# A selective-scan and attention block on eight cores: TensorE's order of work within a round of the stage behind the scans

### What does this kernel compute?

```python
x = x + _L0_conv_ref(_gn(x), ...)     # conv, four scans, then:
    y = y0 + y1.reshape(b, d, w, h).transpose(0, 1, 3, 2).reshape(b, d, L)   # both orders, d = 192
    y = (y - mu) * lax.rsqrt(var + 1e-05) * out_norm_w + out_norm_b
    y = y * jax.nn.silu(z)
    return y @ out_proj_w.T
t = _to_tokens(x)
t = t + _L1_attn_ref(_ln_t(t), ...)   # linear attention, y = (q k^T) v without softmax
t = t + _L1_ffn_ref(_ln_t(t), ...)    # quantised feed-forward
```

### What was edited?

In each round the block of transposes of the normalised y moves from the first place in TensorE's program to the last, behind the out-projection, the transposes to tokens and the Gram product. Its waits move with it. Nothing else differs.

```diff
             for i in range(NCH + LAST):
-                if chunk(i - 1):
-                    e = i - 1
-                    pe.wait_ge(yn_done, e + 1)
-                    need(pe, aff_done, CT * e)
-                    for t in range(CT):
-                        for j in range(4):
-                            last = nc.tensor.transpose(pnorm[:, t, j * 128:(j + 1) * 128],
-                                                       yn[:, e % 2, j, t * HALF:(t + 1) * HALF], keep["ident"][:, :])
-                    last.then_inc(norm_mm, 1)
                 if chunk(i - 4):
                     e = i - 4
                     pe.wait_ge(gate_done, e + 1)
...
                         last = nc.tensor.matmul(pgram[:, 0:C + 1], xh[:, e % 2, j, :], xh[:, e % 2, j, :],
                                                 start=(e == 0 and j == 0), stop=(e == NCH - 1 and j == 3))
                     last.then_inc(gram_mm, 1)
+                if chunk(i - 1):
+                    e = i - 1
+                    pe.wait_ge(yn_done, e + 1)
+                    need(pe, aff_done, CT * e)
+                    for t in range(CT):
+                        for j in range(4):
+                            last = nc.tensor.transpose(pnorm[:, t, j * 128:(j + 1) * 128],
+                                                       yn[:, e % 2, j, t * HALF:(t + 1) * HALF], keep["ident"][:, :])
+                    last.then_inc(norm_mm, 1)
```

### Where does the old version spend its time?

One profiled execution on the slowest core, in us unless ns is written; L12 is line 12 of the kernel. 1 busy time (PEld: TensorE's weight loads), 2 busy tenths in 40 slices (PEclk: granted clock), 3 DMA queues, 4 the chain that ended last, 5 costly groups with the idle time before them and its releaser, 6 DMA issues. The chain is left out here.

```text
span 1387.1 us, 39393 instructions; the slowest of 8 cores (1375.2 to 1387.1 us)
## 1 busy us (share of the span) xinstructions
PE 990.1 (71%) x16926; PEld 740.7 (53%) x16926; DVE 1118.0 (81%) x991; ACT 958.6 (69%) x1375; POOL 1045.0 (75%) x372
## 2 busy tenths in 40 slices
PE   5984027786887777687777877787787877565675
PEld 2331026675776666565666656566666656323364
DVE  3870059999999999999999999999899999225677
ACT  2447028797888888797888879788888879331124
POOL 0000059999999999999999999999999999024204
PEclk9998568999999999999999999999998999765766
DMA  3129976656547474756667675767757650570001
GB/s 70 45 61 296 264 172 149 151 117 141 133 108 156 119 166 106 160 121 134 142 122 157 141 159 140 176 130 151 154 116 159 140 126 13 109 149 0 1 1 46
DMA packets 140692, 173.41 MB, mean 125 GB/s; under 512 B 98694, under 2 KB 108646, under 8 KB 139238
## 3 DMA queue, kind: packets, MB, share of 16 engines
q1 hardware_dynamic: 139654, 160.41, 52.0%
q10 hardware_dynamic: 864, 10.49, 2.4%
HBM read 135.71 MB, written 35.13 MB: 123 GB/s over the span
## 5 line engine op out<-in xcount | busy, mean ns | idle before, releaser
L680 POOL TENSOR_TENSOR u<-dtx,reps 128x2048 f32<-128x2048 f32 x192 | 878.2, 4619 | 11.8 <-DMA reps<-rows 11.8
L728 DVE TENSOR_TENSOR_SCAN arena<-dA,state,u 128x1024 f32<-128x1024 f32 x288 | 657.0, 2332 | 34.5 <-POOL u L680 30.2
L810 PE MATMUL pT<-ident,arena 128*128 128x128 f32 x3072 | 480.9, 304 | 150.3 <-ACT hT L759 80.4
L753 ACT ACTIVATE dA<-dt,Aneg 128x1024 f32<-128x1024 f32 x384 | 431.3, 1123 | 180.3 <-DVE arena L728 148.5
L810 PEld LDWEIGHTS pT<-ident,arena 128*128 128x128 f32 x3072 | 404.2, 197 | 216.8 <-ACT hT L759 108.6
L759 ACT ACTIVATE hT<-pT 128x512 f32<-128x512 f32 x768 | 417.2, 594 | 29.1 <-PE pT L810 27.9
L823 PE MATMUL ybank<-hT,arena 128*32 128x64 f32 x12288 | 281.3, 228 | 130.2 <-ACT hT L759 105.1
L823 PEld LDWEIGHTS ybank<-hT,arena 128*32 128x32 f32 x12288 | 202.9, 113 | 199.4 <-ACT hT L759 138.0
L728 DVE TENSOR_TENSOR_SCAN arena<-dA,u 128x1024 f32<-128x1024 f32 x96 | 214.1, 2272 | 62.9 <-POOL u L680 58.8
L669 POOL TENSOR_TENSOR dtx<-dt,x 128x1024 f32<-128x1024 f32 x48 | 116.0, 2417 | 171.9 <-DMA x<-xs 171.9
L710 DVE TENSOR_TENSOR arena<-pmask,ccol 128x512 f32<-128x512 f32 x128 | 80.7, 671 | 0.0
(11 more groups left out here) (138 smaller groups left out, 595.8 us busy)
## 6 DMA issues: line engine op xcount, KB each, us to landing
reps<-rows SPq DMA_DIRECT2D x256, 256.0 KB, 8.1
dt<-dts SPq DMA_DIRECT2D x96, 256.0 KB, 4.7
x<-xs SPq DMA_DIRECT2D x96, 256.0 KB, 4.8
ytok<-yout SPq DMA_DIRECT2D x192, 64.0 KB, 3.5
dts<-arena ACTq DMA_DIRECT2D x4, 2048.0 KB, 28.7
yprev<-ytok SPq DMA_DIRECT2D x96, 64.0 KB, 3.6
xs<-p_by_rows SPq DMA_DIRECT2D x8, 384.0 KB, 3.0
xs<-arena SPq DMA_DIRECT2D x2, 1536.0 KB, 12.9
```

The costliest lines, as they stand in the source:

```text
L680: nc.gpsimd.tensor_tensor(u[:, P % UP, :, :], dtx2[:, X % 2, :].unsqueeze(1).broadcast_to([128, 2, SEG]), reps[:, rep_slot(step, j), :, :] ...
L728: nc.vector.tensor_tensor_scan(h[:, G % HQ, np, turn], dA[:, U % 2, turn], u[:, U // 2 % UP, U % 2, turn], state[:, col:col + 1] if step % ...
L753: nc.scalar.activation(dA[:, U % 2, :], dt2[:, X % DT_RING, :], ACT.Exp, scale=keep["Aneg"][:, col:col + 1]).then_inc(exp_done, 1)
L810: last = nc.tensor.transpose(pT[:, n % 2, m * 128:(m + 1) * 128], quad[:, 4 * b + m:NP * SEG:TB], keep["ident"][:, :])
```

### How long did it take before?

| | before |
|---|---|
| time, median of 3 runs | 1392.88 us (1389.25 to 1393.37) |
| profiled execution, its own time | 1388.92 us |
| its span, slowest core (all cores: 1375.2 to 1387.1) | 1387.1 us |
| PE busy | 990.1 us (71%) |
| DVE busy | 1118.0 us (81%) |
| ACT busy | 958.6 us (69%) |
| POOL busy | 1045.0 us (75%) |
| PE, DVE, ACT, POOL busy from 1250 to 1320 us | 41.40, 42.31, 11.68, 20.27 us |

### Did it help?

Change in run time: -1.6%.

| | before | after |
|---|---|---|
| time, median of 4 runs each | 1391.22 us | 1368.65 us (1368.37 to 1370.66) |
| ratio, 95% interval | | 0.9836 (0.9821 to 0.9851) |
| span of the profiled execution, slowest core | 1387.1 us | 1366.8 us |
| the stage, median of the 8 cores | 87.15 us | 64.75 us |
| the residual's waits, median of the 8 cores | 26.05 us | 1.9 us |

A forecast was written before the change was run, and what follows sets the result against it. TensorE and VectorE take turns; overlapped, the longer of their rounds, VectorE's 7.8 us, sets the round. 26.3 us of waits - 7 left - 3 at the end = 16 us; 1392.9 - 16 = 1377 us, between 1371 and 1384.

The forecast's parts named there:

- The main cause: VectorE's residual waits for an out-projection that TensorE makes only after the transposes of the y just normalised: 26.3 us in five rounds.
- TensorE's round would run beside VectorE's: In the reordered stage TensorE's 6.5 us runs beside VectorE's 7.8 us; the longer sets the round, about 8 us instead of 13.
- the 7 us of waits that the prediction left: Residual waits remaining in the five rounds: 4 us in the first two (out-projection 3.62 us), 1 us in each other.
- The second term: At the end, last chunk's transposes precede chunk 5's out-projection, 1.9 us; low clock makes that 3.62 instead of 1.88: 3 us more.
- the clock would matter: The end part may meet the low clock, where the out-projection takes 3.62 instead of 1.88 us; within the 3 us loss.
- The way to the other side: Late transposes, scale and shift, gate, out-projection close a ring; low clock, eight rounds lose some 0.5 us each: 1397 us; slower 0.02.

### Why was the prediction right in its mechanism and too small in its size?

The prediction was 1377 us with a range of 1371 to 1384; measured were 1368.65 us, 22.6 us less than the kernel before and below the range.

**The main cause** was foreseen. TensorE took the transposes of the y just normalised ahead of the out-projection of an older chunk, so VectorE's residual waited for both, one after the other, in each of the five rounds that have a normalisation and a residual. With the order turned round the residual's waits fell from 26.05 to 1.9 us (medians of the cores) and the stage, from the first of these transposes to the last copy into the attention matrix, from 87.15 to 64.75 us. Moving the out-projection alone ahead of the transposes gave 18.2 of these 22.4 us; moving only the token transposes and the Gram product ahead made the stage 11.9 us longer.

**That TensorE's round would run beside VectorE's, about 8 us where it was 13,** held: 7.7 us in the changed kernel.

**The step that failed is the 7 us of waits that the prediction left** (4 us in the first two of the five rounds, 1 us in each of the others). The slowest core's profile shows 1.4 us there: 1.43 us in the first round and none in the four others. For the three later rounds the prediction's own rows said so: TensorE's round was 6.5 us even at the low clock and VectorE's 7.8 us, so nothing is left to wait for, and the 1 us each had no reason. For the first two it took 3.62 us for each out-projection, though the first had taken only 2.89 us in the kernel before; they took 2.71 and 1.93 us. The second ended at 1264.58, and VectorE came for it only at 1268.18; with a normalisation of 1.25 us in place of the 4.30 us told below it would have come at about 1265.1, an estimate, and still not have waited.

**The second term, 3 us lost at the end, was 0.1 us.** The last three residuals, in the rounds without a normalisation, took 9.40 us (1286.59 to 1295.99) against 9.33 us before, by these rows of VectorE's timeline of the kernel before:

```profile
1306.29 0.68 DVE L1035 TENSOR_TENSOR x<-p_xin,p_pout 96x512 f32<-96x512 f32 x1 [5.90 <-PE p_pout L1157]
...
1315.62 0.68 DVE L1035 TENSOR_TENSOR x<-p_xin,p_pout 96x512 f32<-96x512 f32 x1 [0.20 <-PE p_pout L1157]
```

The granted clock was 1.00 there, so the transposes that now stand first took 1.05 us instead of 1.9 us and the out-projection 1.88 us; the residual behind them waited 0.24 us.

**One cost was not in the sum.** VectorE's normalisations of rounds 5 to 8 took 12.1 us (4.30, 3.29, 3.27, 1.25) instead of 9.0 (1.25, 3.27, 3.27, 1.25), because with the shorter rounds the one of round 5 now met GpSimd's addition of the two scan orders and a gate. On the slowest cores, from VectorE's aggregation in round 4 to the last residual, 58.2 us became 36.0, 22.2 less; 24.8 of waits gained and 3.1 of stretch lost leave 21.7, and the rest, 0.5 us, is open. So the two terms that were too large (5.6 and 2.9 us) outweigh the cost that was left out. The stretch is worth more than these 3.1 us, since part of it was there before: with the gate cut to 32 of 512 columns the normalisations of rounds 3, 5, 6 and 7 fell from 7.75, 4.30, 3.29 and 3.27 us to 2.21, 1.32, 1.25 and 1.25 us, and the stage by another 10.7 us.

**That the clock would matter** was put into the wrong place. It was booked as a loss of the new order at its end. It was in fact part of what the old order cost: with TensorE's waits filled by unread products, in the old order, waits fell from 5.2 to 2.6 us where the out-projection ran in 1.88 us, and the kernel gained about 7 us; 19.6 of the 26.5 us of waits stayed. In the new order one out-projection still took 3.62 us and nobody waited for it.

**The way to the other side,** a new ring of the late transposes, scale and shift, gate and out-projection, did not appear: the gate that ended at 1274.21 was used by the out-projection at 1283.04, and only the last out-projection waited for its gate, 0.2 us. A ring of another kind is close by, though: with the token transposes moved to the front, while the out-projection stayed behind the transposes of y, the last rounds took 7.8 instead of 3.0 us, as those token transposes wait for VectorE's centring of the round before.

### What carries over to other kernels?

In a loop where each engine takes pieces of several chunks, an in-order engine should first take the piece whose inputs are ready from earlier rounds and for which another engine waits, and last the piece that hangs on this round's work. Look at what each piece waits for, buffers to be freed included: a piece that is old by its chunk can still wait for work of the round before. When the two engines' own rounds are known, compare them before booking a leftover wait: here 6.5 us of TensorE hid wholly beside 7.7 us of VectorE in the steady rounds, and only the first round kept a wait (1.43 us). Look instead at what stretches the longer one.

### What did the runs show of the hardware?

VectorE's normalisation on a 128x192 f32 tile (four instructions, 1.25 us undisturbed) gets much longer beside GpSimd work. In the changed kernel four GpSimd instructions ran from 1248.61 to 1256.80 us, and the normalisation begun at 1249.46 took 7.75 us. GpSimd's timeline:

```profile
1248.61 2.35 POOL L993 TENSOR_TENSOR p_gate<-p_gate,p_aff 96x1024 f32<-96x1024 f32 x1 [13.66 <-ACT p_aff L1119]
1250.92 1.82 POOL L983 TENSOR_TENSOR arena<-arena 128x768 f32<-128x768 f32 x1
1252.70 2.33 POOL L993 TENSOR_TENSOR p_gate<-p_gate,p_aff 96x1024 f32<-96x1024 f32 x1
1254.99 1.81 POOL L983 TENSOR_TENSOR arena<-arena 128x768 f32<-128x768 f32 x1
...
1279.43 2.48 POOL L993 TENSOR_TENSOR p_gate<-p_gate,p_aff 96x1024 f32<-96x1024 f32 x1 [5.22 <-ACT p_aff L1119]
```

The last row shows it in one piece: the gate runs to 1281.91, and the normalisation begun at 1278.76 ends at 1282.03. VectorE's batch statistics are not stretched: at 1262.43, beside the gate of 1260.83 to 1263.19, they took 1.13 us, against 1.10 to 1.14 us in the other rounds.

The Trainium skill, SBUF — State Buffer, section "Who interferes with whom", says that VectorE in a two-port mode, which `tensor_scalar` can enter, and GpSimd share a port pair: whoever issues first has it for the whole instruction, and the other is fully blocked. The traces agree that VectorE is held until GpSimd's instruction ends: 7.75 us beside the long gates, 2.21 us in the same place beside gates cut to 32 columns. That the normalisation runs in such a mode is not shown by a run.

One held instruction can lose more than one GpSimd instruction. The view of the normalisation's line, 1249 to 1262, gives shortest, median and longest of its eight instructions in ns:

```profile
L1027 DVE TENSOR_SCALAR p_yn<-arena,p_ymv,p_yr x8: 367/376/4150, 1249.5 to 1259.7; 128x192 f32<-128x192 f32 x8
```

The longest, 4.15 us, is the second of the four begun at 1249.46. It started at 1251.0, when GpSimd's addition of 1.82 us had just begun, and it lasted through the gate of 2.33 us behind it as well, to 1255.1: 1.82 and 2.33 are 4.15. On each of the eight cores the longest is 4.15 us, and so it is on the slowest core of the kernel before.
